# One meeting of the engines between phases, and a new order of work in the second 16-head attention

## What was changed

At the end of a block the engines now meet once. The semaphores of a phase are cleared by GpSimd in front of the next block, without a second meeting; the last phase alone is ended as before. The table of the exponential is loaded at the end of a projection phase, no longer at the start of an attention phase. In attn1 the queries come first in the plan, and ScalarE makes both halves of group 0's planes; VectorE makes none there (in attn0 it still does half 1). TensorE waits, at the first use of a half of a group's keys, for the planes that the product at hand reads, no longer for all planes of the job ahead of its first product. The plan of attn1 is new throughout.

```diff
 class Phase:
+    done = []
     @contextmanager
     def block(self):
+        if Phase.done:
+            self.nc.clear_and_free_semaphores(Phase.done)
         with self.buffers:
             with self.nc.Block() as block:
                 yield block
-            self.nc.clear_and_free_semaphores(self.semaphores)
-            self.nc.all_engine_barrier()
+        Phase.done = self.semaphores
+    @staticmethod
+    def end(nc):
+        nc.clear_and_free_semaphores(Phase.done)
+        nc.all_engine_barrier()
+        Phase.done = []
...
 # project_phase, scalar
+            K.load_table(act, ACT.Exp, 1)
...
 # attention_phase, scalar
-            K.load_table(act, ACT.Exp)
             for s in steps:
                 kind, n, i = s
-                if kind == "keys" and not n and not i:
+                if kind == "keys" and not n and (not i or not first):
                     w, at = banks.filled(act, work[s]), keys_no[n, i]
                     for j in range(HG):
-                        act.activation(kpad[:, n, j, 0:BANK], w, ACT.Identity,
+                        act.activation(kpad[:, n, j, BANK * i:BANK * i + BANK], w, ACT.Identity,
...
 # attention_phase, vector
-                if kind == "keys" and not n and i:
+                if kind == "keys" and not n and i and first:
...
 # attention_phase, tensor, kind "max"
-                        for y in job.halves:
-                            pe.wait_ge(s_kd[keys_no[job.g, y]], HG)
+                    if not any(other.g == job.g and x in other.halves for other in jobs[:n]):
+                        pe.wait_ge(s_kd[keys_no[job.g, x]], j + heads)
...
 # build
+        Phase.end(nc)
...
 OWN_PLAN = (
-    "KKKQMMMMMMMMKMMMMMMMMMMT "
-    "MMKSSMMSSMMSMSWWWSMMSMSMSMSMSWWKSMSMSMMST "
-    "WWWOMSMSSMMSSMRMMSWWKSSSMMSMKWWWMSMSMSMSMSSMT "
-    "WWWOMSMSSMMSSMWWMSMSMMSSSMMWWSMIMSSRSWSST "
-    "WWWSOSSUSSSWSSWWSSSWSSIPWSSSWCWWOUPC")
+    "QKMMMMMMKMMMKMMMMMMMMMMT "
+    "MSSMSMMSMSKMSWWWSMMSKMMSMSSMSMWWWSMMT "
+    "SSKMMSMMWWSMSMMSOMSMKKMSSWWSSSMMMSWWWSMSSMSMSMMST "
+    "WWRWSSMMSMOSSMSMWWMMSSMSMSMWWSSMSIMSWSSRT "
+    "WWWOSSSUSSSWWSSSWSSIWSSWSSSPWWWOCUPC")
```

## The program it belongs to

```python
x = _layernorm(x + _L0_attn_ref(x, ...))   # causal attention, 16 heads of 8
x = _layernorm(x + _L0_ffn_ref(x, ...))    # attention, 16 heads, keys of 4, no mask; then 8 experts, top 2
x = _layernorm(x + _L1_attn_ref(x, ...))   # causal attention, 16 heads of 64
x = _layernorm(x + _L1_ffn_ref(x, ...))    # 14 experts, top 2, clipped to +-100
```

```python
Q = (hs @ q_w + q_b).reshape(B, S, H, HD).transpose(0, 2, 1, 3)
K = (hs @ k_w + k_b).reshape(B, S, H, KPH).transpose(0, 2, 1, 3)
V = (hs @ v_w + v_b).reshape(B, S, H, KPH).transpose(0, 2, 1, 3)
scores = jnp.einsum('bhsk,bhtk->bhst', Q[..., :KPH], K) / math.sqrt(KPH)
attn = jax.nn.softmax(scores, axis=-1)
ao = jnp.einsum('bhst,bhtv->bhsv', attn, V)
```

## Where the time went without the edit

| | us |
|---|---|
| median of 3 runs | 419.93 |
| lowest and highest run | 418.94, 431.11 |
| the profiled execution's own time | 417.6 |
| its span, slowest core (others from 411.8) | 415.9 |
| TensorE busy in the span | 369.1 (89%) |
| VectorE, ScalarE, GpSimd busy | 263.4, 223.9, 116.4 |
| attn1, from its first matmul to its last eviction | 184.7 to 252.4 |

### Its profile

One profiled execution on the slowest core, in us unless ns is written; L12 is line 12 of the kernel. 1 busy time (PEld: TensorE's weight loads), 2 busy tenths in 40 slices (PEclk: granted clock), 3 DMA queues, 4 the chain that ended last, 5 costly groups with the idle time before them and its releaser, 6 DMA issues. The chain is left out here.

```text
span 415.9 us, 7676 instructions; the slowest of 8 cores (411.8 to 415.9 us)
## 1 busy us (share of the span) xinstructions
PE 369.1 (89%) x2627; PEld 244.4 (59%) x2627; DVE 263.4 (63%) x728; ACT 223.9 (54%) x447; POOL 116.4 (28%) x179
## 2 busy tenths in 40 slices
PE   4789999999999996877899995978899999996991
PEld 2445565666656653543676762865376776564891
DVE  7479999989686600648988501642769885524533
ACT  1232385779688872542577772546266734306543
POOL 6002551811204341105550001404002756301000
PEclk9986999999999997799999998898999999999997
DMA  5060230000000000014026000890744000000000
GB/s 135 0 152 2 51 72 6 9 2 7 4 12 6 5 10 6 2 26 108 10 53 161 4 4 1 284 292 5 185 119 101 2 2 2 0 2 2 1 2 13
DMA packets 25718, 19.33 MB, mean 46 GB/s; under 512 B 11600, under 2 KB 23088, under 8 KB 25552
## 3 DMA queue, kind: packets, MB, share of 16 engines
q1 hardware_dynamic: 25248, 18.45, 17.6%
q0 software_dynamic: 432, 0.39, 0.4%
HBM read 11.09 MB, written 1.18 MB: 30 GB/s over the span
## 5 line engine op out<-in xcount | busy, mean ns | idle before, releaser
L546 ACT ACTIVATE attn_pr<-psum 128x512 f32<-128x512 f32 (+1 forms) x216 | 109.7, 594 | 38.9 <-PE psum L682 38.3
L670 PE MATMUL psum<-kpad,qp 128*128 128x512 f32 (+3 forms) x256 | 82.9, 392 | 4.0 <-ACT qp L532 2.2
L605 DVE TENSOR_REDUCE attn_mx<-psum 128x1 f32<-128x512 f32 x128 | 78.9, 683 | 6.5 <-PE psum L670 6.3
L682 PE MATMUL psum<-qp,kpad 128*128 128x256 f32 (+3 forms) x320 | 78.8, 337 | 0.0
L682 PEld LDWEIGHTS psum<-qp,kpad 128*128 128x128 f32 x320 | 52.8, 190 | 22.6 <-ACT attn_pr L546 13.0
L601 DVE CUSTOM_DVE_ANT_0 psum<-psum,maskq_sb 128x128 f32<-128x128 f32 (+3 forms) x128 | 58.4, 529 | 11.1 <-PE psum L670 10.7
L670 PEld LDWEIGHTS psum<-kpad,qp 128*128 128x128 f32 x256 | 45.9, 194 | 20.6 <-issue 6.0
L695 PE MATMUL psum<-attn_pr,v 128*32 128x256 f32 (+3 forms) x640 | 54.9, 450 | 0.0
L502 POOL TENSOR_SCALAR kpad<-kc,rows_sb,onerow_sb 128x512 fp32r<-128x512 f32 x48 | 36.1, 768 | 48.6 <-PE psum L650 39.9
L130 PE MATMUL psum<-maskq_sb 128*128 128x512 bf16 (+1 forms) x127 | 38.5, 442 | 5.8 <-PEq L67 3.9
L509 POOL TENSOR_SCALAR_AFFINE_SELECT attn_pr<-attn_pr 128x512 f32<-128x512 f32 x32 | 20.2, 635 | 69.0 <-ACT attn_pr L546 69.0
(11 more groups left out here) (188 smaller groups left out, 538.5 us busy)
## 6 DMA issues: line engine op xcount, KB each, us to landing
ex_w<-in_w SPq DMA_DIRECT2D x44, 128.0 KB, 3.5
kc<-khi SPq DMA_DIRECT2D x12, 128.0 KB, 2.3
attn_qa<-attn_qa SPq DMA_DIRECT2D x4, 256.0 KB, 3.3
attn_kb<-attn_ka SPq DMA_DIRECT2D x2, 512.0 KB, 4.8
attn_values<-attn_vs SPq DMA_DIRECT2D x2, 512.0 KB
ex_w<-attn_values SPq DMA_DIRECT2D x2, 512.0 KB, 4.2
kc<-klo SPq DMA_DIRECT2D x6, 128.0 KB, 2.3
qp<-qhi SPq DMA_DIRECT2D x6, 128.0 KB, 2.4
```

The costliest lines, as they stand in the source:

```text
L546: act.activation(pr[chunk_no[n, c] % RING][:, j:j + heads, a:a + w], tiles[at % TILES][:, 0:heads * w].rearrange("p (j q) -> p j q", q=w), ...
L605: last_read = dve.reduce_max(dst, w[:, 0:heads * keys].rearrange("p (j k) -> p j k", j=heads), AX.X, negate=True)
L670: last = pe.matmul(w[:, keys * h:keys * h + keys], qp[:, job.g, q:q + P], kpad[:, job.g, j + h, BANK * x:BANK * x + keys], start=True, sto ...
L682: last = pe.matmul(tiles[at % TILES][:, job.at(c, h)], kpad[:, job.g, j + h, P * c:P * c + P], qp[:, job.g, job.q0 + a:job.q0 + job.qw], s ...
```

## Forecast, written ahead of the run

Bounds where the change acts: the joint between two phases and the second 16-head attention's head; after it, TensorE. Joints 5.2 us plus head 2.5 us make 7.7 us off 419.9, so 412.2 us, range 409.0 to 416.5.

## Timing with the edit

Faster: a run takes 1.5% less time than it did.

| | before | after |
|---|---|---|
| median, us | 420.67 | 413.86 |
| lowest, us | 418.94 | 413.57 |
| ratio (95% interval) | | 0.985 (0.9822 to 0.9878) |
| profiled execution's own time, us | 417.6 | 413.94 |
| its span, slowest core (fastest core), us | 415.9 (411.8) | 411.9 (405.4) |

The account below looks back on a forecast made before the run.

Parts of the forecast that it names:

- 5.2 us from the joints: At the eleven inner joints between phases: dropping the second meeting saves 4.4 us in eight and 0.75 us in three norms.
- 2.5 us from the head: At the start of the second 16-head attention: first maximum 2.8 us earlier, less some 0.3 us of stretched maxima.
- Eight joints at 0.55 us, 4.4 us: At eight of eleven inner joints, where TensorE or ScalarE goes on first: 0.55 us saved each, 4.4 us.
- Three norms at 0.25 us, 0.75 us: At the joints of three norms, where GpSimd starts the chain behind its clear: 0.25 us saved each, 0.75 us.
- The head, 2.8 us earlier at the first maximum: In attn1's head: first maximum's matmul at about 186.6 us on the old axis instead of 189.45, 2.8 us earlier.
- The sixteen maxima then stretch by 0.3 us: In attn1's head: planes come every 0.69 us against 0.60 per maximum, so the first four stretch by some 0.3 us.
- The new order of the rest counted as nothing: In the attention: its new order may give or cost a microsecond, and was counted as nothing.

## Looking back

### Why the prediction came near, and which of its terms were off

The main cause of the gain is the second meeting of the engines at each joint, the place where one phase ends and the next begins: all engines used to wait there for the clear and to meet once more. With the joints alone changed the kernel took 413.0 us, 0.9844 of before (0.9817 to 0.9872); the whole change gave 0.985. With the attention's head, table load and plan alone changed it gave 0.9995 (0.9967 to 1.0024). The prediction had 412.2 us, made of 5.2 us from the joints and 2.5 us from the head; 413.86 us were measured. The direction and the size were right, the split was not. The terms that were forecast came to 5.4 us instead of 7.7 when measured one by one (4.26, 0.02 and 1.1 us, below), while the mean span of the cores fell by 6.5 us (414.8 to 408.3); that 413.86 lies so near to 412.2 is in part luck, since about 1 us of gain came from what nobody had forecast.

- *Eight joints at 0.55 us, 4.4 us.* Right: the pauses at these joints, where TensorE or ScalarE goes on first, shrank by 0.40 to 0.66 us each, 4.26 us in sum.
- *Three norms at 0.25 us, 0.75 us, because the clear "stays" in front of GpSimd's first work at its old price.* This step failed. The clears in front of the later phases went from 11 to 19, and in front of norm2 there are four in a row. Counted from the meeting, GpSimd's first work came 0.52, 0.89 and 0.52 us later in norm1, norm2 and norm3; with both meetings it had been 0.62, 0.71 and 0.62. The three norms together gained nothing (0.10, -0.18 and 0.10 us). With no clear in front of them they were 1.6 us shorter in sum, and the kernel took 412.05 us, the mean of two runs, too few to tell that from 413.86 by itself.
- *The head, 2.8 us earlier at the first maximum.* Right: without the 0.48 us that the joint gave, the first maximum's matmul came 2.78 us earlier behind the stage's first matmul. *The sixteen maxima then stretch by 0.3 us.* This failed: they took 11.33 us instead of 9.66 (VectorE's 185.10 to 196.43 after). The plan asks for the second half of the keys as the ninth product, and its bank stays held until ScalarE has made all four planes from it. In a ring of four banks the fourth product behind it needs that bank, so TensorE stood for 1.53 us and VectorE for 1.20. With those keys in a bank outside the ring the pause was gone, the maxima took 10.04 us, 0.38 more than before, and the stage took 65.2 us instead of 66.5, which is 2.4 less than before: the forecast for the head was right but for the held bank. As built, the head gave 1.1 us, not 2.5.
- *The new order of the rest counted as nothing.* Right: the stage is 1.1 us shorter, and all of it is there when the first score starts (15.6 us behind the stage's first matmul, 16.8 before).
- *What was not forecast.* With the joints alone the mean span of the cores fell by 6.1 us (414.8 to 408.7), and the pauses explain 4.3. The stages in which the rest lies, as means over the cores of one profiled execution each (these two lie 5.5 us apart), are attn0 (-1.2 us), route0 (-1.3) and the joint behind moe0 (-0.7), against attn1 (+0.6), moe1 (+0.8) and norm0 (+0.2). The first two go with TensorE's clock. In route0 the granted clock was 0.62 on seven of eight cores before and 1.00 on seven of eight with the joints alone changed. At attn0's head it fell to half on 9 of 16 cores whose TensorE had paused for 2.17 us (the kernel before, and with the head alone changed), and on none of 40 with 1.60 us. With that pause filled by warming products (extra matmuls whose result nobody reads), and both meetings kept, the time of the slowest core stayed (1.0006, interval 0.9968 to 1.0043), but the mean span fell by 1.0 us. So this fall of the clock can be a good part of the 1.8 us; how they divide between the clock in these two stages and the loads behind moe0 stays open.
- *The range of 409.0 to 416.5 us* held the time. That the head's own gain can't be seen in the time of the slowest core is part of the same picture: cores of one execution lie 4 to 10 us apart (411.8 to 415.9 in the profiled one before, 405.4 to 411.9 after), with the longer spans at the lower granted clocks in the main, and a gain of 1 us on all cores is smaller than what that moves.

On the table load, the Trainium skill's page "ScalarE: Activation LUTs", section "What ACT_TABLE_LOAD costs", states about 1.28 us for the load and about 1.38 us more of a drain. The traces agree with the first (1.28 us) and show no such drain beside it: before the change the load at attn1's head started at 184.73, 0.05 us behind the release of ScalarE, and the next activation began at 186.03, 0.02 us behind the load's end. The sum above took the load from the trace and no drain.

### What to carry to other kernels

Where phases are closed by a meeting, a clear and a second meeting, take the second meeting away and look where the clear then stands: ahead of an engine with slack it is free, ahead of the one that starts the next phase's chain it takes the gain back, as in the three norms here. Allocating the next phase's semaphores while the last one's are held breaks their numbers into runs, and each run is a clear of its own. Before counting on an earlier start of a pipeline with a ring of buffers, follow each buffer to its release: an entry that is read four times holds its place four times as long, and what was slack for the reader becomes a wait of the writer.

### What was not expected of the hardware

A pause of TensorE of 2.17 us at the first joint was followed by half clock at attn0's head on 9 of 16 cores, one of 1.60 us on none of 40, one of 1.03 us on none of 8. Where it fell, the first maximum's matmul came 1.65 us later. In all eight traces the granted clock is either full or half. The Trainium skill's page "TensorE: Matmul & The Clock Gate", section "What's actually happening", states the same two levels, 2.4 and 1.2 GHz.

Warming products, matmuls that only keep TensorE busy, can work against themselves. In norm0 of the changed kernel fourteen of them ran in 3.19 us at full clock on core 3, TensorE made four transposes and waited 2.12 us for ScalarE, the clock fell, and seven more ran for 3.04 us at half rate ahead of the transposes that the stage waits for. Without those seven the low clock met the next stage instead, at about the same price (norm0 11.7 us instead of 13.8, project1 7.1 instead of 5.15).
